# Layer 1 attention: reciprocal of the head sums, and GpSimd's product by it, in two halves of 50 queries

### What is the reference?

```python
energy = jnp.einsum('bhqd,bhkd->bhqk', Qh, Kh) * scale
attn = jax.nn.softmax(energy, axis=1)          # over the 16 heads
out = jnp.einsum('bhqk,bhkd->bhqd', attn, Vh)
out = out.transpose(0, 2, 1, 3).reshape(b, -1, D_MODEL)
return out @ Wo_w.T + Wo_b
```

### What does the change do?

The reciprocal of a chunk's 100 sums becomes two instructions of 50 queries each, and each signals by itself. GpSimd's product becomes two instructions, each of 16 heads x 50 queries, and the first waits only for the first half of the reciprocals. TensorE waits for both products. The semaphores' counts are doubled to match.

```diff
             def head_weights(b, par, wait, more):
                 for ch, (k0, kn) in enumerate(KCH):
-                    pool.wait_ge(sem("rcp_done1"), 3 * b + ch + 1)
-                    e = EH[ch][0:kn].rearrange("p a (h t) -> p (a h) t", h=QUAD)
-                    r = SMH[0:kn, ch, :].rearrange("p (a t) -> p a t", a=1)
-                    nc.gpsimd.tensor_tensor(e, e, r.to_broadcast([kn, H, TQ]), ALU.mult).then_inc(sem("p_done1"), 1)
+                    for i in range(2):
+                        pool.wait_ge(sem("rcp_done1"), 6 * b + 2 * ch + i + 1)
+                        t = slice(i * TQ // 2, (i + 1) * TQ // 2)
+                        e = EH[ch][0:kn].rearrange("p a (h t) -> p (a h) t", h=QUAD)[:, :, t]
+                        r = SMH[0:kn, ch, t].rearrange("p (a t) -> p a t", a=1)
+                        nc.gpsimd.tensor_tensor(e, e, r.to_broadcast([kn, H, TQ // 2]), ALU.mult).then_inc(
+                            sem("p_done1"), 1)
                     if ch == 1 and more:
                         blockdiag(1, b + 2, par, wait)
...
                 dve.wait_ge(sem("hsum_done1"), 3 * b + c + 1)
-                nc.vector.reciprocal(SMH[0:kn, c, :], SMH[0:kn, c, :]).then_inc(sem("rcp_done1"), 1)
+                for i in range(2):
+                    s = SMH[0:kn, c, i * TQ // 2:(i + 1) * TQ // 2]
+                    nc.vector.reciprocal(s, s).then_inc(sem("rcp_done1"), 1)
...
             def values1(b, par, c):
                 k0, kn = KCH[c]
-                pe.wait_ge(sem("p_done1"), 3 * b + c + 1)
+                pe.wait_ge(sem("p_done1"), 6 * b + 2 * c + 2)
```

### What does the profiler show before the change?

The page is one execution under the profiler, slowest core; times in us unless marked ns, Lnnn a source line. Parts: engine busy times, 40 slices in busy tenths (PEclk is TensorE's granted clock), DMA queues, the critical chain, the costliest instruction groups (busy, mean ns, idle before and its releaser), DMA issues.

```text
span 1628.2 us, 26358 instructions
## 1 busy us (share of the span) xinstructions
PE 1350.2 (83%) x9414; PEld 837.2 (51%) x9415; DVE 888.4 (55%) x1736; ACT 468.1 (29%) x949; POOL 517.4 (32%) x397
## 2 busy tenths in 40 slices
PE   5788999999983999999996689999996517999980
PEld 3455666666661555555553455555554414666650
DVE  3565666635555000000002789999999595555546
ACT  2232333341211222222221233333332112433430
POOL 2121312120002111111111156666665224555540
PEclk9888999999986999999998799999999557999995
DMA  9100100003044000000003500000000501222226
GB/s 281 42 20 9 27 18 18 19 2 118 19 162 143 23 23 26 23 23 26 22 20 105 200 19 19 18 18 18 18 9 1 198 0 42 78 80 78 80 70 194
DMA packets 62538, 93.93 MB, mean 58 GB/s; under 512 B 6689, under 2 KB 43497, under 8 KB 62497
## 3 DMA queue, kind: packets, MB, share of 16 engines
q1 hardware_dynamic: 53184, 67.94, 13.2%
q0 software_dynamic: 9312, 25.44, 5.0%
HBM read 75.72 MB, written 17.63 MB: 57 GB/s over the span
## 4 chain that ended last, share of the span: by engine, by line
PE 66%; DVE 16%; issue 8%; ACT 3%; DMA 3%; POOL 2%; SPq 2%; DVEq 0%; POOLq 0%; ACTq 0%
PE PS L1616 7%; PE PS L1777 7%; PE PS L1628 7%; PE PS L1657 7%; PE PS L1315 4%; DVE head_max L1189 4%; PE PS L1367 3%; PE PS L1304 3%; PE PS L1513 3%; PE PS L1706 3%; PE PS L1388 2%; PE PS L1429 2%; PE PS L1501 2%; DVE work L1167 2%; PE PS L1381 2%
## 5 line engine op out<-in xcount | busy, mean ns | idle before, releaser
L479 POOL TENSOR_TENSOR arena<-arena,head_sum 121x1600 f32<-121x1600 f32 (+1 forms) x48 | 171.2, 3568 | 147.1 <-DVE head_sum L1173 147.1
L358 POOL DMA_INDIRECT work<-tokens,token_of_row x97 | 94.2, 971 | 269.9 <-PE PS L1603 257.1
L1102 DVE TENSOR_TENSOR work<-work,PS 128x512 f32<-128x512 f32 x32 | 22.0, 688 | 233.4 <-PE PS L1628 233.4
L823 DVE TENSOR_REDUCE neg_max<-PS 100x2 f32<-100x722 f32 x128 | 114.8, 908 | 59.6 <-PE PS L1367 57.2
L365 POOL DMA_INDIRECT pairs_y<-work,pair_of_row x97 | 95.7, 987 | 143.1 <-ACT work L653 142.2
L1616 PE MATMUL PS<-arena,work 128*128 x516 | 130.5, 385 | 0.0
L1777 PE MATMUL PS<-arena,work 128*128 x260 | 124.0, 599 | 0.0
L1304 PE MATMUL PS<-arena 128*128 128x361 f32 x256 | 99.9, 527 | 27.6 <-DMA arena<-in_ctx_t 26.9
L1628 PE MATMUL PS<-arena,work 128*128 x256 | 121.5, 596 | 0.0
L349 POOL TENSOR_TENSOR arena<-arena,consts 128x200 f32<-128x200 f32 x64 | 45.8, 737 | 237.2 <-PE PS L1388 230.4
L1657 PE MATMUL PS<-arena,work 128*128 x256 | 115.1, 592 | 0.0
(11 more groups left out here) (239 smaller groups left out, 2485.0 us busy)
## 6 DMA issues: line engine op xcount, KB each, us to landing
arena<-in_L_ffn_w SPq DMA_DIRECT2D x40, 512.0 KB, 8.8
arena<-in_ctx_t SPq DMA_DIRECT2D x32, 361.0 KB, 3.1
arena<-in_L_ffn_wg SPq DMA_DIRECT2D x8, 1024.0 KB, 8.1
arena<-pairs_y SPq DMA_DIRECT2D x8, 800.0 KB
arena<-in_L_ffn_w SPq DMA_DIRECT2D x16, 256.0 KB, 9.0
tokens<-arena SPq DMA_DIRECT2D x8, 400.0 KB
work<-pairs_y SPq DMA_DIRECT2D x16, 200.0 KB
arena<-in_L_xattn_w SPq DMA_DIRECT2D x2, 1024.0 KB, 12.0
```

Of the source, the lines that this page charges most:

```text
L479: nc.gpsimd.tensor_tensor(e, e, r.to_broadcast([kn, H, TQ]), ALU.mult).then_inc(sem("p_done1"), 1)
L823: nc.vector.tensor_reduce(NMX4[0:TQ, 2 * (a % 2):2 * (a % 2) + 2, a // 2], PS[0:TQ, 2 * (a % 2):2 * (a % 2) + 2, 0:NK], axis=AX.X, op=ALU. ...
```

### How fast was the old version?

| | before |
|---|---|
| time, median of 3 runs | 1633.14 us (1631.64 to 1634.11) |
| time of the profiled execution | 1630.09 us |
| its span, first to last instruction | 1628.2 us |
| busy in the span: PE / DVE / ACT / POOL | 1350.2 / 888.4 / 468.1 / 517.4 us |
| of the 80 us from 1100 to 1180: PE / DVE / ACT / POOL busy | 72.35 / 77.01 / 27.41 / 48.75 us |
| the 48 products on POOL (L479), all | 171.2 us, mean 3568 ns |

### What happened to the run time?

The kernel needs nearly the same time, 0.44% less.

| | before | after |
|---|---|---|
| time, median of 11 runs each | 1635.21 us | 1626.66 us |
| ratio after/before, 95% interval | | 0.9956 (0.9944 to 0.9969) |
| profiled execution: time, span | 1630.09, 1628.2 us | 1631.88, 1630.0 us |
| start of first product to start of the 43rd (14 batches) | 285.78 us | 282.27 us |
| start of first to start of last (48th) product | 319.18 us | 314.84 us |

What follows compares the result with a forecast made beforehand. The prediction took a loop of reciprocal, product and additions through VectorE and GpSimd to bound two chunks in three. 6.1 us less there and 1.6 us more in the other 16 gave -4.5 us: 1628.7 us, range 1624 to 1634.5.

Steps and rivals of the forecast that it cites:

- a ring that sets the pace: Layer 1's attention: reciprocal, product and additions wait on each other across VectorE and GpSimd, setting two chunks' period in three.
- That only an earlier start gains, and a second product costs: Layer 1's attention: starting the product after half the reciprocals saves 0.30 us; GpSimd pays another fixed part, 0.11 us.
- TensorE's product with the values: TensorE in the attention loop: comes over a microsecond after its weights are ready, so gains and loses nothing.
- GpSimd's second fixed part: GpSimd's product split in two: an extra fixed cost of 0.11 us, from four copies of 200 columns against 1600 columns.
- The other term of a ring chunk: VectorE's reciprocal in two chunks of three: half takes 0.48 us, so 0.30 saved of 0.78.
- the net in a ring chunk: Two chunks of three in the attention: 0.19 us less each, 6.1 us less over 32 chunks.
- The cost in the third kind of chunk: The 16 chunks where VectorE sets the pace: second reciprocal costs about 0.1 us each, 1.6 us more.
- The sum: Whole kernel: 6.1 us less in 32 chunks and 1.6 us more in 16 give -4.5 us.
- The strongest way to the other side: VectorE's second reciprocal held by the first product: over a microsecond more in each of 48 chunks, some 1690 us in all.
- Shorter rows on GpSimd: GpSimd's product in halves: rows of 50 columns may be dearer and eat the gain; no size given.

### Why was the prediction right, and where it was off?

**The main cause.** The kernel is faster because GpSimd's product starts half a reciprocal earlier, in a ring that sets the pace: reciprocal on VectorE, product on GpSimd, first addition on VectorE, which cannot run while the product does, then the other additions, then the next reciprocal. The product starts 0.55 us after the reciprocals' start and not 0.86 (of the 100 sums in one instruction), it takes 3.75 us in two parts and not 3.57, and two of three chunks take 6.49 us and not 6.61 to 6.62. 32 such chunks are 4.0 us, and the trace has 3.5 us over the 14 batches that it can be read in (285.78 to 282.27) and 4.3 us from the first product to the last. The measured gain is 0.44%, 7.2 us (5.1 to 9.2).

**That a ring sets the pace: right.** The prediction took VectorE's busy time to be partly standing still, with the first addition waiting for GpSimd's product in two chunks of three. With the product cut to 8 of 16 heads the addition took 0.98 us instead of 1.81, and the kernel 24.5 us less. In that kernel the same halves brought nothing (266.87 against 266.86 us for 14 batches). That the addition is held while the product runs is what the Trainium skill states, "SBUF — State Buffer", section "Who interferes with whom": a VectorE instruction with two inputs in SBUF contends with a GpSimd instruction that reads SBUF; what they share is an exclusive lock, and the order of issue decides which of the two blocks. The traces agree: the addition, which began 2.61 us after the product, ended 0.85 us after it, and at the end of the stage it lasted 3.80 us and ended 0.86 us after the product.

**That only an earlier start gains, and a second product costs: right.** With the reciprocal in halves and the product whole, the kernel did not move (0.9994, interval 0.9984 to 1.0004). With the product in halves behind a whole reciprocal it was slower by 0.36%, 5.9 us, close to 32 times 0.18. Cut at 24 and 76 queries instead of 50 and 50, the product started 0.38 us after the reciprocals' start, the chunks took 6.29 us and the kernel was 0.81% faster than before. TensorE's product with the values neither gained nor lost, as the prediction had it: it waited for GpSimd's product three times before and three times after, for 11.0 and 10.3 us in all.

**GpSimd's second fixed part: mis-sized.** The prediction had 0.11 us, worked out from four small copies of another shape; it is 0.18 us (3.75 less 3.57). The other term of a ring chunk was right: 0.30 us saved were forecast and 0.31 (0.86 less 0.55) measured. So the net in a ring chunk fell from 0.19 to 0.125 us, and 6.1 us to 4.0.

**The cost in the third kind of chunk: not there.** In one chunk of three the residual update comes between, and the prediction had VectorE's own work set the pace; it charged 0.1 us for the second reciprocal in these 16 chunks, 1.6 us. Two halves take 0.79 us together against 0.78 for one, as each takes 0.437 us and the second starts under the end of the first. With the reciprocal alone in halves the gaps there were 7.12 and 7.30 us against 7.11 and 7.29, so it costs 0.01 us. With the whole change they are 7.16 and 7.21, the same on average. VectorE's own work is also not all of that pace: its additions wait there for GpSimd's masked copies, the second one taking 0.77 us instead of 0.57, and with the product cut to 8 heads these gaps were 0.4 us shorter.

**The sum: near, by two errors that cancel.** -4.5 us were forecast, and the traces show -4.0 to -4.3. That is partly luck, as one term was 2.1 us too good and the other 1.6 us too bad. The measured 7.2 us are more than both.

**The strongest way to the other side: did not come.** The prediction feared that the product would hold the second reciprocal as it holds the addition. The second reciprocal, with one input, was not held. But it starts 0.16 us before the product in the trace, and it was over before the product had run 0.3 us, so it was hardly put to the test; with parts of 24 and 76 queries it ran 0.41 us beside the product, and the pair still took 0.79 us. Shorter rows on GpSimd cost no more than the 0.18 us: a pair of products took 3.75 us with 50 and 50 columns and 3.71 with 24 and 76.

**What stays open.** 7.2 us were measured. The ring holds 4.0 to 4.3, and at the reloads near the end the profiled execution of the change was 4.86 us ahead. Another part goes with TensorE's clock. In the last two batches it stays at the lower of its two levels longer in some executions than in others; two profiles that differ in this differed by 1.8 us over the last five gaps between products. The mean granted clock of a whole execution was 0.919 or more in 9 of 11 runs of the change and in 3 of 27 of the kernel before, and the kernel before took 2.9 us less in such runs (1632.1 against 1635.0). As an estimate from these, the difference of the shares (0.82 less 0.11) times 2.9 us is 2.1 us; in which stretch it lies, the mean does not show. Among runs of like clock the change is worth 5.4 us (1632.1 to 1626.7) or 4.7 us (1635.0 to 1630.3, two runs only), close to what is located. Why the change has the higher clock more often was not tried, and chance is not ruled out: with halves in two chunks of three the ring gained the same, the higher clock came in 1 of 8 runs, and 4.4 us were measured. What is left is about 1 us or less; the stretch behind the last scatter alone differed by 9 us between profiles (44.0 to 52.7).

### What carries over to other kernels?

When two engines are both far from idle, look for a ring between them: an instruction whose duration changes with its neighbour's end (1.81 us here, 0.98 when free) holds a wait that is counted as busy. Such a ring is shortened by letting the slow part start on the first piece of its input. A smaller first piece gained more: 24 columns of 100 gained 13.2 us where 50 gained 7.2. No smaller one was run; it pays only as long as the producer has the second piece ready when the first is through. Splitting the slow part costs its fixed part each time (0.18 us), and a split on one side only gained nothing (reciprocal in halves, 0.9994) or lost (product in halves, 1.0036).

### What did the runs show of the hardware?

VectorE can get in between two products that GpSimd has ready back to back, if it is waiting when the first ends. In the ring it comes too late for that, as the addition starts about 1 us after the first half has ended; at the end of the stage it was seen once. Timeline of the kernel after from 1252 to 1260 us:

```profile
1254.17 4.49 POOL L481 TENSOR_TENSOR arena<-arena,head_sum 121x800 f32<-121x800 f32 x2 [2.73 <-DVE head_sum L1178]
...
1254.75 0.43 DVE L759 BATCH_NORM_STATS2 bn_stats<-X 100x6 f32<-100x256 f32 x1
1255.10 1.81 DVE L1170 TENSOR_TENSOR work<-arena 119x800 f32<-119x800 f32 x1
1256.94 2.15 DVE L1171 TENSOR_TENSOR work<-work 119x400 f32<-119x400 f32 x1
```

The two products take 4.49 us and not 3.75: the addition runs between them and ends at 1256.91, and the next addition of two SBUF operands is then held until the second product ends at 1258.66. The statistics, with one SBUF input, run beside a product in their usual 0.43 us. The hold works the other way too: two masked copies that met the addition took 2.17 us in the kernel before (from 1180.23 us), as long as four of them take ahead of the attention (2.15 us).

Two reciprocals of 437 ns take 0.79 us together, while two products of 1898 ns take 3.75: on both engines the durations of neighbours overlap by 0.05 to 0.08 us, so a pair is to be read from start to end and not as a sum.
